# A new order behind the front, and the gelu of nine expert tiles split between VectorE and ScalarE

### What is the reference?

```python
# L1_xattn, per batch: 1024 rows f, 154 context rows t, 256 columns
h = jnp.tanh(txt_proj[:, None, :, :] + feat_proj[:, :, None, :] + b)
rho = jnp.einsum('bftd,d->bft', h, w[:, 0])
...
w_s = jnp.tanh(jnp.einsum('bfd,od->bfo', txt_h, Wcw) + bcw)
b_s = jnp.tanh(jnp.einsum('bfd,od->bfo', txt_h, Wcb) + bcb)
x = x + jnp.tanh(g_xattn[1]) * (w_s * features + b_s)
# L1_ffn, on layernorm(x): router, softmax, the two best of E = 8 experts
def new_gelu(x):
    return 0.5 * x * (1.0 + jnp.tanh(c * (x + 0.044715 * x ** 3)))
for e in range(E):
    h = new_gelu(x_flat @ w1[e].T + b1[e])      # 256 -> 1024
    output = output + cw[:, e:e + 1] * (h @ w2[e].T + b2[e])
```

### Which lines change?

Tiles 0 to 8 get a gelu in parts (`bend_gelu`): VectorE takes `hid_acc` out with bias and factor 0.5, makes the polynomial in a new buffer `bend`, ScalarE makes one tanh of 128x512 per half tile, and VectorE multiplies. From tile 9 on the gelu stays ScalarE's. Eleven tiles lay beside the rounds (0 to 10), now nine do; TensorE, VectorE, ScalarE, GpSimd and SyncE all get a new order behind the front: group 1 is routed before tile 0, and SyncE issues the weights of the next tiles ahead of its wait for a round. The new semaphores and the new buffer (1024 words a partition) are left out below.

```diff
...
@@ -370,8 +377,8 @@
         ORDER = [(r, c, j) for r in range(TR) for c in range(DC) for j in range(4) if 4 * r + j < TI]
         ROUND = len(ORDER)
         HALF = R // 2
+        EARLY = 9
         ROUND_AT = [0, 4, 8]
-        KEEP_AT = 13
 
 
         FUSED = [(4, 1, 0, 0, 0, 0), (5, 1, 0, 1, 0, 1), (6, 2, 0, 2, 1, 1), (8, 4, 1, 0, 1, 1), (12, 1, 2, 0, 1, 1),
@@ -453,35 +460,35 @@
                     g = sum(m >= hi for hi in STAGES)
                     sp.wait_ge(tiles_ready, 1 + g)
                     sp.wait_ge(scattered[g], 32 * GROUPS[g][1])
+                if m >= 2:
+                    sp.wait_ge(row_turned, m - 1)
+                    sp.wait_ge(row_t_ready, m - 1)
                 at = bass.ds(sp.value_load(tile_at_i[:, m:m + 1], min_val=0, max_val=REGION // P - 1) * P, P)
                 sp.dma_start(row_in[m % 2], rows_d[at, :]).then_inc(row_landed[m % 2], 16)
 
-            def expert_tile(m):
-                if m + 3 < MOE_TILES:
-                    sp.wait_ge(hid_made, m * 2 + 4)
-                    load_w1(m + 3)
-                if m == KEEP_AT:
-                    keep_x(2)
-                if m + 4 < MOE_TILES:
-                    sp.wait_ge(row_turned, m + 3)
-                    sp.wait_ge(row_t_ready, m + 3)
-                    load_rows(m + 4)
+            def next_w1(m):
+                if m < MOE_TILES:
+                    if m >= 2:
+                        sp.wait_ge(hid_made, m * 2 - 2)
+                    load_w1(m)
 
             load_w1(0)
             load_w1(1)
             load_rows(0)
             load_rows(1)
+            load_rows(2)
+            next_w1(2)
+            load_rows(3)
             keep_x(1)
-            sp.wait_ge(row_turned, 1)
-            sp.wait_ge(row_t_ready, 1)
-            load_rows(2)
-            sp.wait_ge(hid_made, 2)
-            load_w1(2)
-            sp.wait_ge(row_turned, 2)
-            sp.wait_ge(row_t_ready, 2)
-            load_rows(3)
             for m in range(MOE_TILES):
-                expert_tile(m)
+                next_w1(m + 3)
+                if m == STAGES[1] - 4:
+                    keep_x(2)
+                if m == STAGES[1] - 2:
+                    load_rows(m + 2)
+                    load_rows(m + 3)
+                if m + 4 < MOE_TILES and m + 4 not in (STAGES[1], STAGES[1] + 1):
+                    load_rows(m + 4)
                 if m in ROUND_AT:
                     rho_round(UNITS - 1, ROUND_AT.index(m) + 1)
                     if m == ROUND_AT[-1]:
@@ -577,16 +584,14 @@
             rstd_rows(0)
             scatter_rows(0)
             rstd_rows(1)
-            add_rows(0)
-            add_rows(1)
             scatter_rows(1)
-            for m in range(2, 13):
+            for m in range(11):
                 add_rows(m)
             rstd_rows(2)
-            for m in range(13, 16):
-                add_rows(m)
+            add_rows(11)
+            add_rows(12)
             scatter_rows(2)
-            for m in range(16, MOE_TILES):
+            for m in range(13, MOE_TILES):
                 add_rows(m)
 
         @block.scalar
@@ -756,39 +761,43 @@
                     if f % 4 == 3:
                         v.then_inc(hid_ready, 1)
 
+            def bend_gelu(m):
+                for h in range(2):
+                    act.wait_ge(bend_ready, m * 2 + h + 1)
+                    w = bend[:, h * 512:(h + 1) * 512]
+                    nc.scalar.activation(w, w, ACT.Tanh).then_inc(bend_tanh, 1)
+
             L = UNITS - 1
             tanh_rows(L, 0, 0, 10)
             attend_exp(0)
             tanh_rows(L, 0, 10, 24)
             attend_gates(0)
-            tanh_rows(L, 0, 24, 62)
+            tanh_rows(L, 0, 24, 66)
             picks_exp_of(0)
-            tanh_rows(L, 0, 62, ROUND)
+            tanh_rows(L, 0, 66, ROUND)
             tanh_rows(L, 1, 0, 10)
             attend_exp(1)
-            tanh_rows(L, 1, 10, 22)
+            tanh_rows(L, 1, 10, 24)
             attend_gates(1)
-            tanh_rows(L, 1, 22, 40)
-            gelu(0)
-            tanh_rows(L, 1, 40, 56)
+            tanh_rows(L, 1, 24, 52)
             picks_exp_of(1)
-            gelu(1)
-            tanh_rows(L, 1, 56, 72)
-            gelu(2)
-            tanh_rows(L, 1, 72, ROUND)
+            tanh_rows(L, 1, 52, 68)
+            bend_gelu(0)
+            tanh_rows(L, 1, 68, ROUND)
             for it in range(2, IT):
-                tanh_rows(L, it, 0, 12)
+                tanh_rows(L, it, 0, 14)
                 for k in range(4):
-                    gelu(4 * it - 5 + k)
-                    tanh_rows(L, it, 18 * k + 12, min(18 * k + 30, ROUND))
+                    bend_gelu(4 * it - 7 + k)
+                    tanh_rows(L, it, 18 * k + 14, min(18 * k + 32, ROUND))
+            gelu(9)
+            gelu(10)
+            attend_exp(2)
             gelu(11)
-            attend_exp(2)
+            attend_gates(2)
             gelu(12)
-            attend_gates(2)
-            for m in range(13, 17):
-                gelu(m)
+            gelu(13)
             picks_exp_of(2)
-            for m in range(17, MOE_TILES):
+            for m in range(14, MOE_TILES):
                 gelu(m)
 
         @block.vector
@@ -1494,6 +1503,31 @@
                 dve.wait_ge(y_added, m + 1)
                 nc.vector.tensor_scalar(row_out[par], row_out[par], row_gate[:, slot], None, ALU.mult).then_inc(y_ready, 1)
 
+            def bend_gelu(m):
+                e = dve.value_load(owner_i[:, m:m + 1], min_val=0, max_val=E - 1)
+                x_half = hid_t[m % 2]
+                for h in range(2):
+                    at = slice(h * 512, (h + 1) * 512)
+                    dve.wait_ge(hid_made, m * 2 + h + 1)
+                    for f in range(4 * h, 4 * h + 4):
+                        n = slice(f * P, (f + 1) * P)
+                        v = nc.vector.tensor_scalar(x_half[:, n], hid_acc[:, n], bias_up[:, bass.ds(e * FC + f, 1)], 0.5, ALU.add, ALU.mult)
+                    bend_link(v)
+                    bend_link(nc.vector.tensor_tensor(bend[:, at], x_half[:, at], x_half[:, at], ALU.mult))
+                    bend_link(nc.vector.tensor_scalar(bend[:, at], bend[:, at], 8.0 * GELU_A * GELU_C, 2.0 * GELU_C, ALU.mult, ALU.add))
+                    nc.vector.tensor_tensor(bend[:, at], bend[:, at], x_half[:, at], ALU.mult).then_inc(bend_ready, 1)
+                for h in range(2):
+                    at = slice(h * 512, (h + 1) * 512)
+                    dve.wait_ge(bend_tanh, m * 2 + h + 1)
+                    nc.vector.scalar_tensor_tensor(x_half[:, at], bend[:, at], 1.0, x_half[:, at], ALU.add, ALU.mult).then_inc(bend_out, 1)
+
+            bends = [0]
+
+            def bend_link(ins):
+                bends[0] += 1
+                ins.then_inc(bend_step, 1)
+                dve.wait_ge(bend_step, bends[0])
+
             L = UNITS - 1
             attend_scores(0)
             attend_dots(0)
@@ -1503,58 +1537,58 @@
             route_picks(0)
             route_gates(0)
             route_places(0)
+            rho_round(L, 0)
             lay_tiles(0)
-            rho_round(L, 0)
             attend_scores(1)
             attend_dots(1)
             post(1)
+            post_rows(1)
+            post_rows_t(1)
+            route_picks(1)
+            route_gates(1)
+            route_places(1)
             dve.wait_ge(bias_y_in, 16)
             dve.wait_ge(tiles_ready, 1)
             take_rows(0)
             take_rows(1)
-            post_rows(1)
-            post_rows_t(1)
+            lay_tiles(1)
+            bend_gelu(0)
             take_rows(2)
+            rho_round(L, 1)
             take_y(0)
-            route_picks(1)
-            route_gates(1)
-            take_rows(3)
-            take_y(1)
-            route_places(1)
-            lay_tiles(1)
-            take_rows(4)
-            rho_round(L, 1)
-            take_y(2)
-            for m in range(3, 7):
+            for m in range(1, EARLY):
+                bend_gelu(m)
                 take_rows(m + 2)
+                if m == 4:
+                    rho_round(L, 2)
+                if m == 8:
+                    rho_round(L, 3)
                 take_y(m)
-            rho_round(L, 2)
-            for m in range(7, 11):
-                take_rows(m + 2)
-                take_y(m)
-            rho_round(L, 3)
-            m = 11
-            take_rows(m + 2)
-            take_y(m)
+            take_rows(11)
+            take_y(9)
             attend_scores(2)
-            take_rows(m + 3)
+            take_rows(12)
             attend_dots(2)
-            take_y(m + 1)
-            take_rows(m + 4)
+            take_y(10)
+            take_rows(13)
             post(2)
-            take_y(m + 2)
-            take_rows(m + 5)
+            take_y(11)
+            take_rows(14)
             post_rows(2)
-            take_y(m + 3)
             post_rows_t(2)
+            take_y(12)
+            take_rows(15)
             route_picks(2)
```

(84 more changed lines are left out.)

### Where does the old version spend its time?

The page is one execution under the profiler, slowest core; times in us unless marked ns, Lnnn a source line. Parts: engine busy times, 40 slices in busy tenths (PEclk is TensorE's granted clock), DMA queues, the critical chain, the costliest instruction groups (busy, mean ns, idle before and its releaser), DMA issues.

```text
span 1533.4 us, 25561 instructions
## 1 busy us (share of the span) xinstructions
PE 1239.6 (81%) x8562; PEld 786.3 (51%) x8562; DVE 1005.6 (66%) x2379; ACT 1035.7 (68%) x1752; POOL 142.1 (9%) x186
## 2 busy tenths in 40 slices
PE   4677687699888888888888887867879785849997
PEld 2456565444544435444434443323446454849996
DVE  3488998889999989999989987765330101521211
ACT  0232332399999889999979999988888791223332
POOL 1000000000000000000000000002230010122222
PEclk8678877799999989999999999888789997979999
DMA  6950000000000000000000000053423313356662
GB/s 232 339 170 1 0 0 0 0 1 3 1 4 3 0 12 3 0 2 2 0 11 1 4 3 1 3 224 113 149 77 97 102 42 111 84 164 177 189 175 66
DMA packets 49507, 98.40 MB, mean 64 GB/s; under 512 B 6920, under 2 KB 39304, under 8 KB 42760
## 3 DMA queue, kind: packets, MB, share of 16 engines
q1 hardware_dynamic: 40680, 88.17, 16.9%
q0 software_dynamic: 7152, 8.53, 3.3%
q10 hardware_dynamic: 1584, 0.53, 0.2%
HBM read 67.74 MB, written 30.28 MB: 64 GB/s over the span
## 4 chain that ended last, share of the span: by engine, by line
DVE 33%; PE 32%; ACT 16%; issue 13%; POOL 2%; DMA 1%; DVEq 1%; ACTq 0%; SPq 0%; POOLq 0%
ACT arena L670 13%; PE pa L1937 9%; PE pf L1957 7%; PE pr L1742 3%; DVE arena L1069 3%; DVE arena L933 2%; DVE arena L1074 2%; DVE arena L1106 2%; PE pa L1681 2%; DVE arena L1095 2%; PE pf L1728 2%; DVE arena L1119 1%; DVE arena L936 1%; POOL rows_d L564 1%; DVE arena L1022 1%
## 5 line engine op out<-in xcount | busy, mean ns | idle before, releaser
L670 ACT ACTIVATE arena<-arena 128x512 f32<-128x512 f32 x1248 | 775.8, 716 | 61.3 <-PE pr L1742 39.6
L1742 PE MATMUL pr<-arena 128*32 128x512 f32 x2496 | 350.7, 647 | 72.4 <-ACT arena L670 66.0
L1937 PE MATMUL pa<-arena 128*128 128x128 f32 x1248 | 163.5, 294 | 38.9 <-issue 26.7
L1742 PEld LDWEIGHTS pr<-arena 128*32 128x32 f32 x2496 | 63.4, 112 | 244.0 <-ACT arena L670 168.8
L1937 PEld LDWEIGHTS pa<-arena 128*128 128x128 f32 x1248 | 160.3, 210 | 53.6 <-issue 50.3
L754 ACT ACTIVATE arena<-pa,arena 128x128 f32<-128x128 f32 x312 | 87.5, 377 | 116.0 <-PE pa L1937 115.5
L1957 PE MATMUL pf<-arena 128*128 x624 | 142.8, 381 | 0.0
L1479 DVE TENSOR_SCALAR arena<-arena 128x1 int32<-128x1 f32 x39 | 6.0, 154 | 207.5 <-PE pf L1927 207.4
L1957 PEld LDWEIGHTS pf<-arena 128*128 128x128 f32 x624 | 115.1, 189 | 24.4 <-issue 9.2
L1493 DVE TENSOR_TENSOR arena<-pf,arena 128x256 f32<-128x256 f32 x39 | 16.6, 425 | 131.5 <-PE pf L1957 128.9
L574 POOL DMA_INDIRECT out<-arena x39 | 60.7, 1558 | 352.8 <-DVE arena L1495 350.2
(11 more groups left out here) (274 smaller groups left out, 1776.8 us busy)
## 6 DMA issues: line engine op xcount, KB each, us to landing
arena<-in_w SPq DMA_DIRECT2D x47, 1024.0 KB, 12.5
rows_d<-arena SPq DMA_DIRECT2D x1, 17028.0 KB, 61.1
arena<-rows_d SPq DMA_DIRECT2D x39, 132.0 KB
arena<-in_x SPq DMA_DIRECT2D x2, 1024.0 KB, 12.2
rho_d<-arena SPq DMA_DIRECT2D x64, 20.0 KB
arena<-rho_d SPq DMA_DIRECT2D x4, 320.0 KB, 3.4
arena<-in_mask SPq DMA_DIRECT2D x2, 616.0 KB, 9.7
arena<-in_w_up_t SPq DMA_DIRECT2D x1, 1024.0 KB, 9.7
```

What stands on the lines that cost most here:

```text
L670: nc.scalar.activation(ring[:, k % RING, :], feat_t[:, u, c, :], ACT.Tanh, bias=col).then_inc(h_ready, 1)
L1742: v = mm(pr[32 * j:32 * j + 32, :], window[:, c, 31 - r:63 - r], ring[:, kk % RING, :], start=r == 0 and c == 0, stop=last)
L1937: v = mm(hid_acc[:, f * P:(f + 1) * P], w1[m % 2][:, k * FF + f * P:k * FF + (f + 1) * P], row_t[:, k * P:(k + 1) * P], start=k == 0, stop ...
```

### What were the times without the change?

| | before |
|---|---|
| median of three runs | 1538.11 us (1528.79 to 1542.59) |
| profiled execution | 1535.25 us, span 1533.4 us |
| busy in the span | PE 81%, ACT 68%, DVE 66%, POOL 9% |
| mean granted TensorE clock | 0.899 of full speed |

### What was predicted before the run?

The prediction took a serial loop through VectorE to bound the rounds and TensorE the rest: down(0) at 1147 us, eight loops of 19.7 to 1305, then 75 and 165.5 gave 1545, 12 over the span before; predicted 1548 us, range 1520 to 1570.

### Faster or slower?

Run time went up by 0.69%.

| | before | after |
|---|---|---|
| median | 1537.16 us (6 runs, 1528.79 to 1542.59) | 1547.2 us (6 runs, 1545.65 to 1548.26) |
| ratio after / before | | 1.0069, 95% interval 1.004 to 1.0098 |
| profiled execution | 1535.25 us, span 1533.4 us | 1548.26 us, span 1546.4 us |

A forecast was written before the change was run, and what follows sets the result against it.

The forecast's parts named there:

- a serial loop: Tiles beside the rounds: VectorE's next gelu waits for take_y, so for down; 19.5 to 21.5 us a tile against 16.9 before.
- The loop's terms: One down's end to the next: take_y 1.2, polynomial 6.2, tanh and product 1.4, up 3.8 to 6.1, tanh rows 1.9, down 3.7.
- The sum: down(0) ends at about 1147 us; eight loops of 19.7 us end at 1305; then 75 and 165.5 us give 1545.
- ScalarE's gain: In tiles 0 to 8, 2.16 us of gelu becomes two tanh of about 0.65 us: some 8 us over nine tiles.
- The load of weights: End of the rounds: TensorE's 10.6 us wait for weights issued behind the round's store goes, as SyncE issues them earlier.
- From the last round to up(18): Behind the rounds TensorE bounds: eight tiles of 7.3 us and about 15 us of routing work and waits, 75 us.
- two more tiles would hide the work of group 2: Behind the rounds: the group 2 chain gets two more tiles to hide in; no separate size given.
- The way to the other side: Ups at high clock and more polynomial overlap: loop 17 us, kernel 1518 us; faster by over 1% given chance 0.17.
- The stall at tile 0: At tile 0 lay_tiles(1) stands ahead of bend_gelu(0), which holds ScalarE too; no size given.

The follow-up runs named there:

- order alone: Kernel after the change with the whole gelu back on ScalarE in tiles 0 to 8, new order kept: 1485.87 us, ratio to before 0.9644.

### Why was the prediction right, and where its terms were off?

The forecast was 1548 us, the kernel took 1547.2 us; it was to be slower by a little, and was.

**The main cause: a serial loop that the split of the gelu made.** In VectorE's list the gelu of tile m+1 stood behind take_y(m), which waits for the down product of tile m; TensorE's next up waits for that gelu, and its next down comes behind the up. There is one buffer for the result of up, so the next up cannot start before. The forecast named this loop and gave it 19.5 to 21.5 us a tile. It measured 20.45 us a tile over eight tiles. With the same operations and VectorE's gelu moved ahead of take_y alone, the tiles took 13.9 us each and the kernel 1492.9 us, 54 us less than the 1547.2 us as changed. With the gelu whole on ScalarE in the new order it took 1485.9 us. By the profiled executions, from the end of the front to the end, the split cost 63.6 us (537.7 - 474.1) and the new order gave 50.2 (524.3 - 474.1). The difference, 13.4 us, is the result as these two executions show it; the medians lie 10.0 us apart. Of the 63.6 us the place in VectorE's list makes 53.6 (537.7 - 484.1). The other 10.0 lie in rounds 0 and 1, where VectorE's first gelu waits behind its laying out of group 1's tiles; moving that alone gave 6 us, and what makes the rest was not tried.

**The loop's terms.** Forecast and measured, in the turn from 1242.28 us: take_y with hand-overs and the register load behind it 1.9 and 1.4 us; polynomial 6.2 and 6.0; tanh and product 1.4 and 0.75, since the first half's tanh is done while the second half's polynomial is made; up 3.8 to 6.1 and 6.35 (6.0 to 6.5 in the eight); the turning of the rows behind it 0.5 and 0.2; the products for eight tanh operations 1.9 and 1.85; down 3.7 and 3.7. The sum went by 19.7 a turn, and with the other terms as forecast (15.6) that leaves 4.1 us for the up, near the high clock. All eight ups ran mostly at the low one, so this term was 2.2 us too small, and four others that were too large hid most of that. The turns took 20.45 us on average, 0.75 more than the sum had, so 6 us over eight. The forecast began the turns at 1147 us, and they began at 1140.5: the two errors cancelled, and the end came at 1304.1 us where 1305 was said. The agreement of the total to 1 us is thus luck in part, and so is that of the turn; that the loop is there, and what stands in it, is not.

**ScalarE's gain was sized rightly and worth nothing.** Two tanh of 0.63 us replaced 2.16 us of gelu, 0.9 us a tile, as said. In the eight tiles of the loop ScalarE waited 41.5 us for VectorE's polynomial. Even with the loop gone the last round took 56.0 us with the split and 56.5 with the whole gelu: ScalarE's share of that round fell from 55.99 to 52.25 us, but TensorE was busy for 50.5 us of it and the two wait for each other.

**The load of weights was seen, its worth undersized.** The forecast counted the 10.6 us wait for expert weights that SyncE issued behind a round's store, and did not price the waits of the same kind at the ends of rounds 1 and 2 (6.2 and 6.4 us). The up behind each of the three waits took 5.8 to 6.1 us as well, where 3.8 us is its time at the high clock. Moving these stores two tiles later in the kernel before gave 30 us by itself. The rest of what the order gives over that (20.7 us by the profiled executions: 494.8 - 474.1) lies mostly in rounds 0 and 1 (12.5 us), where one expert tile lies in place of three; it was not taken apart. The forecast did not separate what the order would give alone, so it gave no hint that the better kernel was the order without the split.

**From the last round to up(18)** the forecast said 75 us from the end of down(8), though its own terms (eight tiles of 7.3 us and about 15 us) add up to 73.4, and 76.8 were measured. That two more tiles would hide the work of group 2 (softmax to scatter, which the rows of tile 17 wait for) came true. TensorE's wait for these rows, kernel before and order alone:

```profile
1356.76 0.69 PE L1927 MATMUL pf<-arena 128*128 128x128 f32 x2 [15.44 <-DMA arena<-rows_d]
...
1310.65 0.44 PE L1928 MATMUL pf<-arena 128*128 128x128 f32 x2 [2.35 <-DMA arena<-rows_d]
```

With only the stores moved in the kernel before it was still 15.2 us; in the kernel after it was 1.3 us. From the last copy of `pr` to up(18) TensorE stood idle for 40.2 of 95.5 us before; from the end of down(8) to up(18) for 11.1 of 76.8 us after. That this stretch is bounded by TensorE's work was not quite so: up(17) waited 4.1 us behind take_rows(17), which stood behind take_y(15) and (16), and these waited for GpSimd's stores (10.3 us of VectorE's idle time there), issued behind its eight scatters. That this wait cost the kernel time is read from the trace, and was not tried. From up(18) to the end it took 165.5 us, as said.

**The way to the other side, and lay_tiles.** The way in which it could have ended faster, a loop of 17 us with ups at the high clock, did not come: in the loop TensorE idles 5.4 us ahead of an up, which then runs mostly at the low clock. The stall at tile 0, where VectorE lays out group 1's tiles (lay_tiles(1)) ahead of its first gelu, was named and not priced. With the laying moved behind that gelu alone the kernel took 1541.1 us, 6 us less.

### What carries over to other kernels?

When work moves from a full engine to an emptier one, write down what stands ahead of it in that engine's list and what that waits for: here 7.2 us of work a tile in an engine that had room cost 6.5 us a tile, by standing behind an add that waits for the product of the tile before. Try a new order and a new division of work one at a time, since here the order gave 50 us and the division took 64. A store that waits for a result in a list of loads holds every load behind it: here three such stores, moved two tiles later, gave 30 us.

### What did the runs show of the hardware?

TensorE's clock was low behind gaps of a few microseconds in the loop. Windows of the kernel after, from the last row ahead of a wait to the down behind it: us, PE busy, PEld, DVE, ACT and POOL busy, PEclk, DMA share, GB/s.

```profile
1242.00:1245.00 3.00, 2.97 (x26) 0.68 (x24) 2.07 (x7) 2.49 (x5) 0.98 (x1) 1.00 0.03 11
1245.00:1250.40 5.40, 0.00 (x0) 0.01 (x1) 5.13 (x12) 1.60 (x4) 0.57 (x1) 0.86 0.22 24
1250.40:1256.80 6.40, 6.38 (x34) 6.35 (x34) 0.66 (x1) 5.45 (x9) 0.00 (x0) 0.58 0.01 3
1256.90:1262.50 5.60, 5.60 (x37) 3.43 (x40) 0.63 (x4) 4.45 (x8) 0.00 (x0) 1.00 0.65 211
```

TensorE idles for 5.4 us, and the up behind it gets 0.58 of full speed, mostly the 1.2 GHz level, and takes 6.35 us; then the clock is back at 1.00. With the loop gone the gap was 1.7 us, and the same product took 3.81 us at 1.00. So in this loop a wait of 5.4 us cost its own length and some 2.5 us more. The gap just ahead does not decide alone: at one and the same place a gap of 3.83 us was followed by an up of 3.81 us in the kernel before and by one of 5.44 us with the stores moved, and with VectorE's gelu one place earlier a gap of 2.6 us was followed by 5.44 us. The Trainium skill, "TensorE: Matmul & The Clock Gate", section "What's actually happening", says that the engine's clock is passed at half rate when it has idled and at full rate once it has been busy. By that rule, the trace agrees: 0.58 behind the idle 5.4 us, 1.00 behind the up.

VectorE with two tensor operands against one: 128x512 in f32 took 0.694 us as a product of two buffers and 0.428 us as an operation on one buffer with two constants, a ratio of 1.6. The Trainium skill, "VectorE: DVE Perf Modes", section "The perf-mode tier table", lists f32 in SBUF at double rate for the second kind and single rate for the first. By that rule, the trace agrees in direction, with 1.6 in place of 2 for an operation of this size.

The front ended at 1004.7 or 1005.2 us in two of the kernels and at 1008.7 to 1009.9 in the others, though nothing in it was changed; what moved it stays open. Differences of that size between spans should be taken from a common point in the program.
